# A mixture-of-experts layer with its expert loop written out, index lists read in place, and two accumulators for the scatter-adds

## The chip, the cores and the metric

The kernel runs on one core of a Trainium2 chip. The time is device microseconds of one execution; of the kernel before there are three timed runs. The profile comes from one more execution, which has a clock of its own (the span from the first instruction to the last).

## The reference

The program is one decoder layer over four sequences of 512 tokens with 512 features (2048 tokens in all):

1. `x = layernorm(x + attention(x))`, with 16 heads of 32 and a causal mask,
2. `x = layernorm(x + cross_attention(x, ctx))`, 16 heads again,
3. `x = layernorm(x + moe(x))`.

The third step is the one that the change is about. A router picks 8 of 64 experts for each token, with softmax weights that are renormalised over the 8:

```python
logits = xf @ router_weight                      # 2048 x 64
topw, topi = top_k(softmax(logits), 8); topw /= topw.sum(-1)
# each expert takes its tokens in order, 256 at most
h  = silu(xe @ gate_proj[e]) * (xe @ up_proj[e])  # 512 -> 192
ye = h @ down_proj[e]                             # 192 -> 512
out[token] += weight * ye                         # summed over a token's experts
```

## The kernel before

The kernel has three phases, each ended by a barrier of all engines.

**Attention phase.** Both attentions, one sequence after the other, by a loop over three sequences and a written-out last one. SyncE (SP) issues most copies here, above all `stack_group`, which lays the parts of Q and K side by side for the next group of heads. At the end of each sequence SP stores the normalised rows `o_sb` twice: into `xg` (in the trace `x_and_gates`; a row is 512 features and 64 gates) and into `acc` (in the trace `residual_sum`), on which the experts' results are then added. GpSimd (POOL) writes the token number of each expert's slots into the table `slot_token` by 32 small indirect stores for each sequence. Once, at the start, SP writes the rows of padding: four stores of zeros (`mask`) for each block of 128 rows (L402, L403).

**Expert phase.** 64 experts with 256 slots each (two tiles of 128, `RT` = 2), in a loop over quads (`QUAD` = 4), whose last quad is written out. For one expert:

- SP loads the weights `gu` (768 KB, L1135) and `dn` (256 and 128 KB, L1137, L1138) into one of two buffers, as soon as VectorE (DVE) is done with the buffer's last contents.
- POOL gathers the expert's 256 rows from `xg` into `xe`, one of four buffers, by two indirect copies (L1157). Their index list is first copied out of the tile `slots` into `idx` (L1153), since the column's number is a register in the loop; the copy is waited for by a semaphore.
- TensorE (PE) turns `xe` by eight transposes (`turn`, L1198), multiplies it by gate and up in three passes of high and low parts (`inner`, 36 matmuls of 256 columns, L1204), and by down (`outer`, 10 matmuls of 512 columns, L1231). The order on PE in step e is `turn(e+2)`, `inner(e+1)`, `outer(e)`.
- ScalarE (ACT) and DVE make high and low parts, silu and product. ACT writes `y` with the gate as scale (`weigh`, L1294), into one of two buffers.
- POOL adds `y` onto `acc` by two indirect accumulating copies (the scatter, L1174), with an index list copied into `scatter_idx` (L1168).

A scatter reads rows of `acc` and writes the sums back. Two experts can have the same token, so the scatter of one expert must have landed before that of the next is issued. POOL's queue holds that order; a step of it is

```python
pool.tensor_copy(scatter_idx[u % 2], slots[...]) ; pool.wait_ge(scatter_idx_ready, ...)
pool.wait_ge(y_read, ...)                      # ACT has written y
two indirect adds onto acc                     # L1174
next_gather: copy idx, wait for it, two indirect gathers for expert e + 5   # L1153, L1157
pool.wait_ge(scattered, ...)                   # this expert's scatter has landed
pool.sem_inc(added, 1)                         # L1180; weigh waits for it before it reuses y
```

All of POOL's copies are on the software queue (q0), and SP's on the hardware queue (q1).

**Final phase.** SP loads `acc` by four copies of 1 MB into `r0` to `r3` (L1407). For each sequence DVE takes the moments (`bn_stats` L1428, `bn_aggr` L1431), POOL makes the inverse deviation (L1418, L1421), DVE normalises (L1440), and SP stores (L1410).

Of the kernel before, what the change touches and what calls it, by code (L numbers as in the profile page):

```python
# [167 lines left out]
def kernel_body(nc, x, ctx_in, ln_g, ln_b, Wq, bq, Wk, bk, Wv, bv, Wo, bo, Wr, gate_up, down, out):  # L168
    xg = nc.dram_tensor("x2_and_gates", [TOK + CAP, XROW], F32).ap()
    acc = nc.dram_tensor("residual_sum", [TOK + CAP, D], F32).ap()  # L170
    table = nc.dram_tensor("slot_token", [SLOTS, 1], I32).ap()
    attention_phase(nc, x, ctx_in, ln_g, ln_b, Wq, bq, Wk, bk, Wv, bv, Wo, bo, Wr, xg, acc, table)
    expert_phase(nc, gate_up, down, xg, acc, table)
    final_phase(nc, acc, out)


def attention_phase(nc, x, ctx_in, ln_g, ln_b, Wq, bq, Wk, bk, Wv, bv, Wo, bo, Wr, xg, acc, table):
    with ExitStack() as ctx:
# [132 lines left out]
        init_stored = sem("init_stored")  # L311

        INIT_STORES = 16 * (1 + 4 * (CAP // P))
# [66 lines left out]
        def _(sp):  # L380
# [64 lines left out]

            def batch(b, last):
                for g in range(1, NC_):
                    stack_group(b, 0, g)
                stack_group(b, 1, 0, "k")
# [13 lines left out]
                for dst in (xg[bass.ds(b * S, S), 0:D], acc[bass.ds(b * S, S), :]):  # L463
# [8 lines left out]
            sp.wait_ge(init_stored, INIT_STORES)  # L472

# [566 lines left out]
QUAD = 4  # L1040


def expert_phase(nc, gate_up, down, xg, acc, table):

    with ExitStack() as ctx:
# [6 lines left out]
        slots = sb("slots", [P, P + RT], I32)  # L1054
        idx = [sb(f"idx{i}", [P, RT], I32) for i in range(4)]
        scatter_idx = [sb(f"scatter_idx{i}", [P, RT], I32) for i in range(2)]
# [5 lines left out]


# [18 lines left out]
        settled = sem("e_settled")  # L1082
# [4 lines left out]
        scattered = sem("scattered")  # L1087
        added = sem("added")
        idx_ready = sem("idx_ready")
        gates_copied = sem("gates_copied")  # L1090
        scatter_idx_ready = sem("scatter_idx_ready")
# [17 lines left out]
        def quads(eng, step):  # L1109

            with eng.Fori(0, E // QUAD - 1) as q:
                for u in range(QUAD):
                    step(q, u, False)
            for u in range(QUAD):
                step(E // QUAD - 1, u, True)

        def count(q, u, ring=1):

            return q * (QUAD // ring) + (u // ring + 1)

        def settle(eng):

            eng.sem_inc(settled, 1)

        @block.sync
        def _(sp):
            sp.dma_start(slots[:, 0:P], table.rearrange("(p n) a -> p (n a)", p=P)).then_inc(slots_loaded, 16)
            sp.wait_ge(e_const, 2)
            with sp.Fori(0, E // QUAD) as q:
                for u in range(QUAD):  # L1130
                    e = q * QUAD + u
                    i = u % 2

                    sp.wait_ge(gu_lo_done, count(q, u))
                    sp.dma_start(gu[i][:, :, :], gate_up[bass.ds(e, 1), :, :].rearrange("a (p c) n -> (a p) c n", c=NC_)).then_inc(gu_loaded[i], 16)  # L1135
                    sp.wait_ge(dn_lo_done, count(q, u))
                    sp.dma_start(dn[i][:, 0, :], down[bass.ds(e, 1), 0:P, :].rearrange("a p n -> (a p) n")).then_inc(dn_loaded[i], 16)  # L1137
                    sp.dma_start(dn[i][P - MIX:P, 1, :], down[bass.ds(e, 1), P:I, :].rearrange("a p n -> (a p) n")).then_inc(dn_loaded[i], 16)  # L1138

        @block.gpsimd  # L1140
        def _(pool):
            pool.memset(ident[:, :], 0.0).then_inc(e_const, 1)
            pool.iota(slots[:, P:P + RT], [[P, RT]], base=TOK, channel_multiplier=1)
# [4 lines left out]
            def gather(q, u):  # L1148

                i = u % 4  # L1150
                e = q * QUAD + u
# [8 lines left out]
            def next_gather(q, u):  # L1160

                pool.wait_ge(gates_copied, q * QUAD + (u + 2))
                gather(q, u + QUAD + 1)

            def step(q, u, last):
                pool.tensor_copy(scatter_idx[u % 2][:, :], slots[:, bass.ds((q * QUAD + u) * RT, RT)]).then_inc(scatter_idx_ready, 1)  # L1168
                pool.wait_ge(scatter_idx_ready, count(q, u))

                pool.wait_ge(y_read, q * QUAD + (u + 3))
                settle(pool)
# [10 lines left out]
            for u in range(QUAD):  # L1183
                gather(0, u)
            next_gather(0, -1)
            quads(pool, step)
            pool.wait_ge(gathered[0], (E // QUAD + 1) * (16 * RT))

        @block.tensor
        def _(pe):  # L1190
            def turn(q, u):

                pe.wait_ge(gathered[u % 4], (q + (u // 4 + 1)) * (16 * RT))

                pe.wait_ge(x_lo_done, q * QUAD + (u + 1))
                for t in range(RT):
                    for c in range(NC_):
                        last = nc.tensor.transpose(ps_x[:, c, t * P:(t + 1) * P], xe[u % 4][:, t, c:D:NC_], ident[:, :])  # L1198
# [8 lines left out]
            def inner(q, u):  # L1207
                i = u % 2
                pe.wait_ge(gu_lo_done, q * QUAD + (u + 1 + 2))
                pe.wait_ge(x_lo_done, q * QUAD + (u + 1 + 1))  # L1210

                pe.wait_ge(h_done, q * QUAD + (u - 1 + 2))
# [7 lines left out]
            def outer(q, u):  # L1220
                i = u % 2
                pe.wait_ge(dn_lo_done, q * QUAD + (u + 1 + 2))
                pe.wait_ge(h_lo_done, q * QUAD + (u + 1))
                pe.wait_ge(y_read, q * QUAD + (u + 2))
# [9 lines left out]
            def step(q, u, last):  # L1234
                if not (last and u + 2 >= QUAD):
                    turn(q, u + 2)
                if not (last and u + 1 >= QUAD):
                    inner(q, u + 1)
                outer(q, u)

            pe.sem_inc(gu_done, 2)
            pe.wait_ge(e_const, 2)
            turn(0, 0)
            turn(0, 1)
            inner(0, 0)
            quads(pe, step)

        @block.scalar
        def _(act):
            def high_gu(q, u):  # L1250

                i = u % 2
                act.wait_ge(gu_loaded[i], (q * 2 + (u // 2 + 1)) * 16)

                act.wait_ge(gu_done, q * QUAD + (u - 1 + 2))
                act.activation(gu_hi[i][:, :, :], gu[i][:, :, :], ACT.Copy).then_inc(gu_hi_done, 1)  # L1256

            def high_dn(q, u):
                i = u % 2
                act.wait_ge(dn_loaded[i], (q * 2 + (u // 2 + 1)) * 32)  # L1260

                act.wait_ge(y_filled, q * QUAD + (u - 1 + 2))
# [3 lines left out]
            def high_x(q, u):  # L1266
                act.wait_ge(x_turned, q * QUAD + (u + 1))
                act.wait_ge(gu_done, q * QUAD + (u - 1 + 2))
                act.activation(xT_hi[u % 2][:, :, :], ps_x[:, :, :], ACT.Copy).then_inc(x_hi_done, 1)

            def gate(q, u):

                i = u % 2
                act.wait_ge(gu_done, q * QUAD + (u + 1 + 2))
                act.wait_ge(h_done, q * QUAD + (u - 1 + 2))
# [3 lines left out]
            def high_h(q, u):  # L1279
                i = u % 2  # L1280
                act.wait_ge(h_done, q * QUAD + (u + 1 + 2))
                act.wait_ge(y_filled, q * QUAD + (u - 1 + 2))
                act.activation(h_hi[i][:, :, :], h[i][:, :, :], ACT.Copy).then_inc(h_hi_done, 1)

            def weigh(q, u):

                i = u % 2
                act.wait_ge(y_filled, q * QUAD + (u + 1 + 2))
                act.wait_ge(gates_copied, q * QUAD + (u + 1))

                act.wait_ge(added, q * QUAD + (u - 1 + 2))
                settle(act)
                for t in range(RT):
                    last = act.activation(y[i][:, t, :], ps_y[:, t, :], ACT.Identity, scale=gate_col[u % 4][:, t, :])  # L1294
                last.then_inc(y_read, 1)

            def step(q, u, last):
                if not (last and u + 2 >= QUAD):
                    high_x(q, u + 2)
# [170 lines left out]
```

## Time and profile before

| | |
|---|---|
| three timed runs | 1829.36, 1833.68 and 1835.8 us, median 1833.68 |
| span of the profiled execution | 1917.1 us (a time of its own besides the span is not recorded) |
| PE, PEld, DVE, ACT, POOL busy | 69%, 56%, 53%, 47%, 38% of the span |
| mean granted TensorE clock | 0.837 |
| moved by DMA | 231.21 MB, 121 GB/s over the span |

The busy shares are averages over the three phases: attention is the first 1160 us, the experts run from there to about 1882 us, and the rest is the final phase. The profiled execution is longer than the timed ones, so a time taken from its rows has to be brought to the scale of the timed runs.

### The profile page before, as it was taken

What the parts mean: (1) busy time and instruction counts of PE and PEld (TensorE: products, weight loads), DVE (VectorE), ACT (ScalarE), POOL (GpSimd) and SP (SyncE); (2) the same over time, 40 slices, a digit from 0 to 9 for tenths busy, and PEclk for the clock granted to TensorE, in tenths of its full rate; (3) what the DMA queues carried; (4) which work ended last, traced back from release to release, by engine and by line L of the source; (5) the groups of instructions that cost most, each with busy time, mean ns of one, the idle gap of its engine ahead of it and who ended that gap; (6) DMA issues with size and microseconds to landing.
All of it is one profiled execution on the core that took longest, in us unless ns stands there. A gap on an engine that the chain in (4) does not pass through costs nothing. (4 is left out here: it accounts for less than half of the span.)

```text
span 1917.1 us, 32325 instructions
## 1 busy us (share of the span) xinstructions
PE 1330.6 (69%) x9288; PEld 1081.0 (56%) x9288; DVE 1007.3 (53%) x2396; ACT 906.7 (47%) x2070; POOL 735.0 (38%) x822
## 2 busy tenths in 40 slices
PE   4887773877873877763877604888778888787770
PEld 3665552654552654552655503777767777677760
DVE  4554761555751546752646413656555556555543
ACT  3563740554631545622636403656555555555540
POOL 2001316102326003235013154566556666565652
PEclk9788886888785888896998756998998989898885
DMA  6222212212231203140213104887888888888866
GB/s 203 68 51 70 70 52 83 51 37 80 59 103 34 67 18 104 36 123 16 74 34 89 45 3 154 240 207 208 219 219 207 209 204 221 205 208 213 204 140 196
DMA packets 110515, 231.21 MB, mean 121 GB/s; under 512 B 26929, under 2 KB 28209, under 8 KB 110385
## 3 DMA queue, kind: packets, MB, share of 16 engines
q1 hardware_dynamic: 72656, 147.72, 25.9%
q0 software_dynamic: 37728, 81.95, 19.7%
q8 instruction: 58, 0.95, 0.2%
q14 instruction: 73, 0.59, 0.1%
HBM read 131.34 MB, written 47.91 MB: 93 GB/s over the span
## 5 line engine op out<-in xcount | busy, mean ns | idle before, releaser
L631 PE MATMUL ring<-ident,probs 128*128 128x128 f32 x1280 | 276.4, 326 | 172.0 <-ACT probs L814 124.0
L814 ACT ACTIVATE probs<-s_bank,neg_max 128x384 f32<-128x384 f32 (+3 forms) x512 | 268.0, 526 | 192.3 <-DVE neg_max L923 158.9
L631 PEld LDWEIGHTS ring<-ident,probs 128*128 128x128 f32 x1280 | 173.3, 161 | 233.6 <-issue 122.3
L1174 POOL DMA_INDIRECT residual_sum<-y,scatter_idx x128 | 243.4, 1902 | 88.8 <-POOL scatter_idx L1168 42.9
L682 PE MATMUL s_bank<-stack_k,stack_q 96*128 96x384 f32 (+3 forms) x512 | 231.8, 471 | 27.9 <-DMA stack_q<-part_q_lo 10.9
L1204 PE MATMUL ps_gu<-exT_hi,gu_hi 128*128 128x256 f32 x768 | 240.6, 313 | 0.0
L1204 PE MATMUL ps_gu<-exT_lo,gu_hi 128*128 128x256 f32 x768 | 233.2, 304 | 0.0
L1198 PE MATMUL ps_x<-eident,xe 128*128 128x128 f32 x512 | 93.7, 337 | 199.3 <-DMA xe<-x_and_gates,idx 196.8
L1204 PE MATMUL ps_gu<-exT_hi,gu_lo 128*128 128x256 f32 x768 | 231.9, 302 | 0.0
L1198 PEld LDWEIGHTS ps_x<-eident,xe 128*128 128x128 f32 x512 | 77.3, 214 | 224.4 <-issue 113.8
L1327 DVE TENSOR_TENSOR gu_lo<-gu,gu_hi 128x1536 fp32r<-128x1536 f32 x64 | 112.8, 1762 | 169.3 <-ACT gu_hi L1256 157.2
L923 DVE CUSTOM_DVE_ANT_0 s_bank<-s_bank,mask 128x128 f32<-128x128 f32 (+3 forms) x256 | 123.8, 503 | 112.8 <-PE s_bank L682 70.1
L923 DVE CUSTOM_DVE_ANT_0 s_bank<-s_bank,mask,least 128x128 f32<-128x128 f32 (+3 forms) x256 | 137.6, 555 | 73.9 <-PE s_bank L682 71.8
L822 ACT ACTIVATE probsT<-ring 128x128 f32<-128x128 f32 (+3 forms) x256 | 111.2, 434 | 125.5 <-PE ring L631 79.6
L1157 POOL DMA_INDIRECT xe<-x_and_gates,idx x130 | 138.2, 1063 | 78.8 <-POOL idx L1153 55.1
L1204 PEld LDWEIGHTS ps_gu<-exT_hi,gu_hi 128*128 128x128 f32 x768 | 166.0, 216 | 0.0
L1204 PEld LDWEIGHTS ps_gu<-exT_lo,gu_hi 128*128 128x128 f32 x768 | 164.7, 215 | 0.0
L1204 PEld LDWEIGHTS ps_gu<-exT_hi,gu_lo 128*128 128x128 f32 x768 | 163.7, 213 | 0.0
L682 PEld LDWEIGHTS s_bank<-stack_k,stack_q 96*128 96x128 f32 x512 | 119.6, 234 | 66.2 <-issue 32.4
L578 POOL DMA_INDIRECT slot_token<-ids,slot x128 | 126.1, 985 | 41.5 <-issue 37.8
L930 DVE COPY probsT<-ring 128x128 f32<-128x128 f32 (+3 forms) x256 | 124.8, 487 | 27.0 <-PE ring L631 15.4
L1256 ACT ACTIVATE gu_hi<-gu 128x1536 fp32r<-128x1536 f32 x64 | 94.9, 1482 | 64.9 <-DMA gu<-in_gate_up 64.9
(177 smaller groups left out, 2704.1 us busy)
## 6 DMA issues: line engine op xcount, KB each, us to landing
gu<-in_gate_up SPq DMA_DIRECT2D x64, 768.0 KB
stack_q<-part_q_hi SPq DMA_DIRECT2D x256, 64.0 KB, 2.1
dn<-in_down SPq DMA_DIRECT2D x64, 256.0 KB
stack_k<-part_k_hi SPq DMA_DIRECT2D x192, 64.0 KB, 2.0
stack_k<-part_k_lo SPq DMA_DIRECT2D x128, 64.0 KB, 2.0
dn<-in_down SPq DMA_DIRECT2D x64, 128.0 KB
stack_q<-part_q_lo POOLq DMA_DIRECT2D x80, 64.0 KB, 2.3
xin<-in_x SPq DMA_DIRECT2D x4, 1024.0 KB, 5.6
```

The lines of the kernel that those rows point to most:

```text
L578: pool.indirect_dma_start(table, bass.IndirectOffsetOnAxis(ap=slot8[:, t, j:j + 1], axis=0), ids[:, t:t + 1], None, bounds_check=SLOTS - 1 ...
L631: last = nc.tensor.transpose(bank[:, P * i:P * (i + 1)], src, ident[:, :])
L682: nc.tensor.matmul(s_bank[n % 4][:, 0:cols], stack["q", buf][:, j, qi * P:(qi + 1) * P], stack["k", buf][:, j, 0:cols], start=True, stop=T ...
L814: act.activation(probs[n % PROBS][:, 0:cols], s_bank[n % 4][:, 0:cols], ACT.Exp, bias=neg_max[g % 2][:, qi, j:j + 1], scale=-1.0, accum_ou ...
L822: act.activation(probsT[n % TURNED][:, 0:cols], bank[:, 0:cols], ACT.Copy).then_inc(free, 1)
L923: dve.tensor_tensor_reduce(s, s, mask[:, S - cols:S], -SCALE, first, ALU.add, ALU.min, neg_max[g % 2][:, qi, j:j + 1]).then_inc(maxed, 1)
L930: dve.tensor_copy(probsT[n % TURNED][:, 0:cols], bank[:, 0:cols]).then_inc(free, 1)
L1157: pool.indirect_dma_start(xe[i][:, t, :], None, xg, bass.IndirectOffsetOnAxis(ap=idx[i][:, t:t + 1], axis=0)).then_inc(gathered[i], 16)
L1174: pool.indirect_dma_start(acc, bass.IndirectOffsetOnAxis(ap=scatter_idx[u % 2][:, t:t + 1], axis=0), y[u % 2][:, t, :], None, compute_op=A ...
L1198: last = nc.tensor.transpose(ps_x[:, c, t * P:(t + 1) * P], xe[u % 4][:, t, c:D:NC_], ident[:, :])
L1204: last = nc.tensor.matmul(dst, s, m, start=(n == 0), stop=(n == len(ops) - 1))
L1327: dve.tensor_tensor(gu_lo[i][:, :, :], gu[i][:, :, :], gu_hi[i][:, :, :], ALU.subtract).then_inc(gu_lo_done, 1)
```

## The change

- The loop over quads is gone: all 64 experts are written out on every engine, with constant semaphore counts and addresses.
- The index lists are read straight from the tile `slots`; `idx`, `scatter_idx`, their copies and the waits for them are gone.
- There are two accumulators, `acc[0]` for even experts and `acc[1]` for odd ones. POOL issues a scatter when ACT has written `y` and the scatter of two experts before has landed; it no longer waits for the scatter that it has just issued. `weigh` waits on the same count itself.
- `acc[0]` begins as the normalised rows, as before; `acc[1]` is set to zero in the attention phase (`zero_second`, 1 MB for each sequence in two copies by SP), and its padding rows at the start (four more stores).
- The final phase loads both (8 MB instead of 4) and adds them: two tiles of each sequence on DVE, two on POOL.

```diff
-    acc = nc.dram_tensor("residual_sum", [TOK + CAP, D], F32).ap()
+    acc = [nc.dram_tensor(f"residual_sum{i}", [TOK + CAP, D], F32).ap() for i in range(2)]
...
-                for dst, width in ((xg, XROW), (acc, D)):
+                for dst, width in ((xg, XROW), (acc[0], D), (acc[1], D)):
...
+            def zero_second(b):
+                rows = acc[1][bass.ds(b * S, S), :].rearrange("(t p) d -> p t d", p=P)
+                for cols in (slice(0, S - P), slice(S - P, D)):
+                    width = cols.stop - cols.start
+                    sp.dma_start(rows[:, :, cols], mask[:, 0:width].unsqueeze(1).to_broadcast([P, NT, width])).then_inc(zero_stored, 16)
+
             def batch(b, last):
                 for g in range(1, NC_):
                     stack_group(b, 0, g)
+                zero_second(b)
                 stack_group(b, 1, 0, "k")
...
-            sp.wait_ge(e_const, 2)
-            with sp.Fori(0, E // QUAD) as q:
...
+            for e in range(E):
+                i = e % 2
+                if e >= 2:
+                    sp.wait_ge(gu_lo_done, e - 1)
+                sp.dma_start(gu[i][:, :, :], gate_up[e, :, :].rearrange("(p c) n -> p c n", c=NC_)).then_inc(gu_loaded[i], 16)
...
-                settle(pool)
-                pool.tensor_copy(idx[i][:, :], slots[:, bass.ds(e * RT, RT)]).then_inc(idx_ready, 1)
-                pool.wait_ge(idx_ready, count(q, u))
-                settle(pool)
+                if e >= 4:
+                    pool.wait_ge(gates_copied, e - 3)
                 for t in range(RT):
                     pool.indirect_dma_start(xe[i][:, t, :], None, xg,
-                                            bass.IndirectOffsetOnAxis(ap=idx[i][:, t:t + 1], axis=0)).then_inc(gathered[i], 16)
+                                            bass.IndirectOffsetOnAxis(ap=slots[:, e, t:t + 1], axis=0)).then_inc(gathered[i], 16)
...
+            def scatter(e):
+                pool.wait_ge(y_read, e + 1)
+                if e >= 2:
+                    pool.wait_ge(scattered[e % 2], (e // 2) * (16 * RT))
                 for t in range(RT):
-                    pool.indirect_dma_start(acc, bass.IndirectOffsetOnAxis(ap=scatter_idx[u % 2][:, t:t + 1], axis=0),
-                                            y[u % 2][:, t, :], None, compute_op=ALU.add).then_inc(scattered, 16)
-                if not last:
-                    next_gather(q, u)
-
-                pool.wait_ge(scattered, (q * QUAD + (u + 1)) * (16 * RT))
-                pool.sem_inc(added, 1)
+                    pool.indirect_dma_start(acc[e % 2], bass.IndirectOffsetOnAxis(ap=slots[:, e, t:t + 1], axis=0),
+                                            y[e % 2][:, t, :], None, compute_op=ALU.add).then_inc(scattered[e % 2], 16)
...
+            for e in range(AHEAD_X):
+                gather(e)
+            for e in range(E):
+                scatter(e)
+                if e + AHEAD_X < E:
+                    gather(e + AHEAD_X)
...
-                act.wait_ge(added, q * QUAD + (u - 1 + 2))
+                if e >= 2:
+                    act.wait_ge(scattered[e % 2], (e // 2) * (16 * RT))
...
+                for dst, src in ((r[b], acc[0]), (more[b], acc[1])):
+                    sp.dma_start(dst[:, :, :], src[b * S:(b + 1) * S, :].rearrange("(t p) d -> p t d", p=P)).then_inc(loaded[b], 16)
...
+            def join(b):
+                pool.wait_ge(loaded[b], 32)
+                for t in range(NT // 2, NT):
+                    pool.tensor_tensor(r[b][:, t, :], r[b][:, t, :], more[b][:, t, :], ALU.add).then_inc(f_joined, 1)
...
-                dve.wait_ge(loaded[b], 16)
+                dve.wait_ge(loaded[b], 32)
+                for t in range(NT // 2):
+                    dve.tensor_tensor(r[b][:, t, :], r[b][:, t, :], more[b][:, t, :], ALU.add)
+                dve.drain()
                 for t in range(NT):
+                    if t >= NT // 2:
+                        dve.wait_ge(f_joined, b * (NT // 2) + (t - NT // 2 + 1))
                     dve.bn_stats(stats[:, b, t, :], r[b][:, t, :])
```

The remaining lines of the diff give `turn`, `inner`, `outer` and the steps of ACT and DVE the plain index `e` in place of quad and place in it; their order and their arithmetic stay. `AHEAD_X` is 5, as far ahead as the gather was before.

## Rows read from the trace of the kernel before

**Rows 1.** Waits, whole run: who waited for whom, us in total, times, longest.
```profile
PE ps_x L1198 <- DMA xe<-x_and_gates,idx: 196.8, 57, 67.5
POOL scatter_idx L1168 <- DMA residual_sum<-y,scatter_idx: 116.0, 54, 4.0
```

**Rows 2.** Windows: stretch, its length, busy us (instructions) of each engine, clock, DMA share, GB/s.
```profile
0.00:1100.00 1100.00, 774.65 (x5799) 573.36 (x5800) 575.57 (x1734) 507.35 (x1489) 269.15 (x389) 0.83 0.25 68
20.00:40.00 20.00, 18.42 (x72) 14.50 (x72) 10.66 (x11) 7.90 (x11) 5.04 (x4) 1.00 0.52 169
1196.00:1840.00 644.00, 514.68 (x3231) 470.12 (x3229) 380.18 (x541) 372.16 (x541) 392.37 (x355) 0.90 0.83 212
1204.00:1219.00 15.00, 13.67 (x94) 12.16 (x92) 12.40 (x19) 12.12 (x19) 8.27 (x9) 1.00 0.98 259
1172.00:1178.00 6.00, 1.95 (x8) 1.58 (x8) 0.70 (x1) 0.11 (x1) 4.05 (x6) 0.50 1.03 362
```

**Rows 3.** Timeline of ACT, the instructions of line 1294 (start, us).
```profile
1196.16 1.25 ACT L1294 ACTIVATE y<-ps_y,gate_col 128x512 f32<-128x512 f32 x2
1203.68 1.25 ACT L1294 ACTIVATE y<-ps_y,gate_col 128x512 f32<-128x512 f32 x2
...
1492.28 1.25 ACT L1294 ACTIVATE y<-ps_y,gate_col 128x512 f32<-128x512 f32 x2
```

**Rows 4.** Timeline through one step of POOL, and at the end of the expert phase.
```profile
1499.96 1.63 POOL L1174 DMA_INDIRECT residual_sum<-y,scatter_idx  x1 [0.94 <-POOL scatter_idx L1168]
...
1502.90 0.76 POOL L1153 COPY idx<-slots 128x2 int32 x1
1504.55 2.33 POOL L1157 DMA_INDIRECT xe<-x_and_gates,idx  x1 [0.88 <-POOL idx L1153]
...
1510.95 0.18 POOL L1168 COPY scatter_idx<-slots 128x2 int32 x1 [2.79 <-DMA residual_sum<-y,scatter_idx]
...
1858.00 1.56 POOL L1174 DMA_INDIRECT residual_sum<-y,scatter_idx  x1 [0.82 <-POOL scatter_idx L1168]
1865.10 0.19 POOL L1168 COPY scatter_idx<-slots 128x2 int32<-128x2 int32 x1 [3.69 <-DMA residual_sum<-y,scatter_idx]
1865.19 1.26 ACT L1294 ACTIVATE y<-ps_y,gate_col 128x512 f32<-128x512 f32 x2 [6.85 <-POOLq L1180]
1874.24 1.55 POOL L1174 DMA_INDIRECT residual_sum<-y,scatter_idx  x1 [0.82 <-POOL scatter_idx L1168]
```

**Rows 5.** DMA queues, 1196 to 1840 us: packets, MB, share of 16 engines.
```profile
q0 software_dynamic: 26432, 65.75, 47.6%
q1 hardware_dynamic: 22080, 70.79, 35.7%
```

**Rows 6.** Instruction queue on the page, and PE's waits at loop ends, 1300 to 1800 us.
```profile
q8 instruction: 58, 0.95, 0.2%
...
PEld ps_x L1198 <- issue: 39.4, 12, 6.3
```

**Rows 7.** Timeline of SP: two issues in a row in the attention phase.
```profile
108.05 4.96 SPq L443 DMA_DIRECT2D stack_q<-part_q_hi  x8
123.48 2.41 SPq L443 DMA_DIRECT2D stack_k<-part_k_hi  x4
```

**Rows 8.** Final phase: timeline rows, the hardware queue in 1886 to 1900 us, and groups by form.
```profile
1886.86 2.88 SPq L1407 DMA_DIRECT2D r<-residual_sum  x4
1892.50 2.47 DVE L1428 BATCH_NORM_STATS2 fstats<-r 128x6 f32<-128x512 f32 x4 [36.27 <-DMA r<-residual_sum]
1907.74 3.87 DVE L1440 TENSOR_SCALAR r<-r,fmv,frstd 128x512 f32<-128x512 f32 x8
...
q1 hardware_dynamic: 2102, 4.18, 85.9%
...
L1333 DVE TENSOR_TENSOR dn_lo<-dn,dn_hi 128x512 fp32r<-128x512 f32 x64 | 44.3, 693 | 0.9
L542 POOL TENSOR_TENSOR o_sb<-o_sb,x 128x512 f32<-128x512 f32 x16 | 20.3, 1267 | 1.3
```

More of the change, by code:

```diff
@@ L1052, in sem @@
             return ctx.enter_context(nc.semaphore(name))
-        slots = sb("slots", [P, P + RT], I32)
-        idx = [sb(f"idx{i}", [P, RT], I32) for i in range(4)]
-        scatter_idx = [sb(f"scatter_idx{i}", [P, RT], I32) for i in range(2)]
+        slots = sb("slots", [P, E, RT], I32)
         xe = [sb(f"xe{i}", [P, RT, XROW]) for i in range(4)]
@@ L1086, in expert_phase @@
         gathered = [sem(f"gathered{i}") for i in range(4)]
-        scattered = sem("scattered")
-        added = sem("added")
-        idx_ready = sem("idx_ready")
+        scattered = [sem(f"scattered{i}") for i in range(2)]
         gates_copied = sem("gates_copied")
-        scatter_idx_ready = sem("scatter_idx_ready")
         gu_hi_done = sem("gu_hi_done")
@@ L1107, in expert_phase @@
         block = ctx.enter_context(nc.Block())
[L1109 to L1123, printed above, removed]
         @block.sync
         def _(sp):
-            sp.dma_start(slots[:, 0:P], table.rearrange("(p n) a -> p (n a)", p=P)).then_inc(slots_loaded, 16)
-            sp.wait_ge(e_const, 2)
-            with sp.Fori(0, E // QUAD) as q:
[L1130 to L1138, printed above, removed]
+            sp.dma_start(slots[:, :, :], table.rearrange("(p e t) a -> p e (t a)", p=P, t=RT)).then_inc(slots_loaded, 16)
+            for e in range(E):
[4 more added lines that the diff above has]
+                if e >= 2:
+                    sp.wait_ge(dn_lo_done, e - 1)
+                sp.dma_start(dn[i][:, 0, :], down[e, 0:P, :]).then_inc(dn_loaded[i], 16)
+                sp.dma_start(dn[i][P - MIX:P, 1, :], down[e, P:I, :]).then_inc(dn_loaded[i], 16)
         @block.gpsimd
@@ L1189, in _, with turn @@
+            pool.wait_ge(slots_loaded, 16)
+            for e in range(AHEAD_X):
[4 more added lines that the diff above has]
+                    gather(e + AHEAD_X)
+            for i in range(2):
+                pool.wait_ge(scattered[i], (E // 2) * (16 * RT))
         @block.tensor
         def _(pe):
-            def turn(q, u):
-                pe.wait_ge(gathered[u % 4], (q + (u // 4 + 1)) * (16 * RT))
-                pe.wait_ge(x_lo_done, q * QUAD + (u + 1))
+            def turn(e):
+                pe.wait_ge(gathered[e % 4], (e // 4 + 1) * (16 * RT))
+                if e >= 1:
+                    pe.wait_ge(x_lo_done, e)
@@ L1232, in outer @@
                 last.then_inc(y_filled, 1)
[L1234 to L1241, printed above, removed]
-            pe.wait_ge(e_const, 2)
[L1243 to L1246, printed above, removed]
+            pe.wait_ge(e_const, 2)
+            turn(0)
@@ L1248, in _ @@
+            turn(1)
+            inner(0)
+            for e in range(E):
+                if e + 2 < E:
+                    turn(e + 2)
+                if e + 1 < E:
+                    inner(e + 1)
+                outer(e)
         @block.scalar
         def _(act):
[L1250 to L1255, printed above, removed]
-                act.activation(gu_hi[i][:, :, :], gu[i][:, :, :], ACT.Copy).then_inc(gu_hi_done, 1)
@@ L1293, in weigh @@
+            def weigh(e):
+                act.wait_ge(y_filled, e + 1)
+                act.wait_ge(gates_copied, e + 1)
+                if e >= 2:
+                    act.wait_ge(scattered[e % 2], (e // 2) * (16 * RT))
                 for t in range(RT):
-                    last = act.activation(y[i][:, t, :], ps_y[:, t, :], ACT.Identity, scale=gate_col[u % 4][:, t, :])
+                    last = act.activation(y[e % 2][:, t, :], ps_y[:, t, :], ACT.Identity, scale=gate_col[e % 4][:, t, :])
@@ L1295, in weigh @@
                 last.then_inc(y_read, 1)
-            def step(q, u, last):
-                if not (last and u + 2 >= QUAD):
-                    high_x(q, u + 2)
-                if not (last and u + 1 >= QUAD):
-                    gate(q, u + 1)
-                    high_dn(q, u + 1)
-                    high_h(q, u + 1)
-                weigh(q, u)
-                if not (last and u + 3 >= QUAD):
-                    high_gu(q, u + 3)
-            act.sem_inc(y_filled, 2)
-            act.sem_inc(added, 2)
@@ L1310, in _ @@
[L1310 to L1320 removed]
+            act.wait_ge(e_const, 2)
+            high_gu(0)
+            high_x(0)
+            high_dn(0)
+            high_gu(1)
+            high_x(1)
+            gate(0)
+            high_h(0)
@@ L1322, in _, with low_gu @@
+            high_gu(2)
+            for e in range(E):
+                if e + 2 < E:
+                    high_x(e + 2)
+                if e + 1 < E:
+                    gate(e + 1)
+                    high_dn(e + 1)
+                    high_h(e + 1)
+                weigh(e)
+                if e + 3 < E:
+                    high_gu(e + 3)
         @block.vector
         def _(dve):
-            def low_gu(q, u):
-                i = u % 2
-                dve.wait_ge(gu_hi_done, q * QUAD + (u + 1))
+            def low_gu(e):
+                i = e % 2
+                dve.wait_ge(gu_hi_done, e + 1)
@@ L1348, in product, with low_h @@
                 last.then_inc(h_done, 1)
-            def low_h(q, u):
-                i = u % 2
-                dve.wait_ge(h_hi_done, q * QUAD + (u + 1))
+            def low_h(e):
+                i = e % 2
+                dve.wait_ge(h_hi_done, e + 1)
                 dve.tensor_tensor(h_lo[i][:, :, :], h[i][:, :, :], h_hi[i][:, :, :], ALU.subtract).then_inc(h_lo_done, 1)
-            def step(q, u, last):
-                if not (last and u + 2 >= QUAD):
-                    low_x(q, u + 2)
-                if not (last and u + 1 >= QUAD):
-                    product(q, u + 1)
-                    low_dn(q, u + 1)
-                    low_h(q, u + 1)
-                if not (last and u + 3 >= QUAD):
-                    low_gu(q, u + 3)
-            dve.sem_inc(gu_lo_done, 2)
-            dve.sem_inc(dn_lo_done, 2)
-            dve.sem_inc(h_done, 2)
-            dve.sem_inc(x_lo_done, 1)
-            low_gu(0, 0)
-            low_x(0, 0)
-            low_dn(0, 0)
-            low_gu(0, 1)
-            low_x(0, 1)
-            product(0, 0)
-            low_h(0, 0)
-            low_gu(0, 2)
-            quads(dve, step)
+            low_gu(0)
+            low_x(0)
+            low_dn(0)
+            low_gu(1)
+            low_x(1)
+            product(0)
+            low_h(0)
+            low_gu(2)
+            for e in range(E):
+                if e + 2 < E:
+                    low_x(e + 2)
+                if e + 1 < E:
+                    product(e + 1)
+                    low_dn(e + 1)
+                    low_h(e + 1)
+                if e + 3 < E:
+                    low_gu(e + 3)
 def final_phase(nc, acc, out):
@@ L1389, in final_phase @@
         r = [sb(f"r{b}", [P, NT, D]) for b in range(B)]
+        more = [sb(f"more{b}", [P, NT, D]) for b in range(B)]
         stats = sb("fstats", [P, B, NT, 6])
```

138 lines of the change are left out of this document (63 added, 75 removed).

## The prediction

> **What bounds the kernel now.** I first read the windows, to see which engine fills which stage. In the attention phase DMA is a quarter busy. In the expert phase, 1196 to 1840 us, no engine is full: PE 514.68 us of 644, POOL 392.37, DMA at 0.83 [rows 2]. So something makes the others wait, and the waits come next. PE's first matmul of a step, the transposes of a gathered tile, waits for the gather: 196.8 us, of which 67.5 us is the phase's first, so 129.3 us in 56 waits. POOL waits 116.0 us for a scatter that it has issued itself [rows 1].
>
> The timeline of one POOL step says how the two hang together. The scatter is issued at 1499.96 us and has landed at 1510.95, and the next can be issued only then. Between lie the index copy (0.76 us, then 0.88 us until its semaphore is seen) and the gather that PE will want [rows 4]. These steps lie end to end, with no gap in which POOL could catch up: `y` of this expert was written from 1492.28 to 1493.5 us [rows 3], 6.4 us before its scatter was issued. (The first `y` is at 1196.16 us; the one at 1492.28 is the 29th, the scatter at 1499.96 the 29th too.) POOL is late, so the gather behind its scatter is late, so PE waits. From 1196.16 to 1840 us there are 60 experts at 644 / 60 = 10.7 us. When gathers lay ready, at the start, an expert took 7.52 us [rows 3]; that is PE's own pace at clock 1.00 [rows 2]. The end of the phase shows the chain bare: with no weights and no gathers in flight a scatter still takes 1858.00 to 1865.10 = 7.1 us, the next two follow by 8.1 us each, and ACT waits 6.85 us to write the last `y` [rows 4].
>
> **The change, term by term.** The sum is made against the span of 1917.1 us; the median of the timed runs is 1833.68, or 0.9565 of it, and I scale the result by that, since no row says where the 83 us lie.
>
> *The wait for the own scatter, the index copies and their semaphores go.* POOL's issue for one expert is then two scatter and two gather instructions, about 1.6 + 1.6 + 1.0 + 1.0 us with gaps of 0.3: 6.4 us, up to 1.3 more where an issue stretches (2.33 us in [rows 4]). That is under PE's 7.5, so POOL no longer sets the pace. Next is DMA. From 1196 to 1840 us both queues together took 47.6 + 35.7 = 83.3% of 16 engines [rows 5], that is 536.6 us of work for 60 experts, 8.9 us each. This is more than PE's 7.5, so DMA takes over, and the question is how full it can be kept. Where many gathers and weights were queued the share was 1.03, and from 1204 to 1219 us, with scatters, gathers and weights together, 0.98 [rows 2]. With a scatter always queued behind a scatter I take 0.95, nearer to these rows than to the present 0.83, since weights have only two buffers. 536.6 / 0.95 = 564.8 us, a gain of **79.2 us**. Bounds: 0.98 gives 96, 0.92 gives 61.
>
> What is late next: PE's wait for the gather should become short, 9.4 − 7.5 = 1.9 us an expert at most, and the weights, now issued some 9 us before they are wanted, get tight.
>
> A page of the Trainium skill speaks against this: "DMA: Bandwidth & Descriptors", section "Issuing engines are not separate DMA queues", says that copies of all issuers run on the same 16 engines and interleave, so that issuing more at once saves only issue time. By that rule taken strictly, the gain would be nothing if the present share were already the ceiling; the stretch at 0.98 says that it isn't. It is the third rival below.
>
> *The tail.* From the `y` of 1840 us three experts are left. PE's pace gives the last `y` at 1840 + 3 × 7.5 = 1862.5, and its scatter lands 1.3 + 7.1 us later, at 1871; before, the last scatter was issued at 1874.24 and landed about 7.1 us later, 1881 [rows 4]. Gain **10 us** (8 if the phase stays limited by the scatter).
>
> *The start.* The first gather needs no index copy, about 1.6 us by the copy and semaphore of a step [rows 4], of which I take **1 us**, since the gathers then queue behind weights. Bounds 0 and 1.6.
>
> *Unrolled code.* It has to be fetched. In the first 1100 us PE ran 11,599 recorded instructions; the whole run fetched 58 packets of the larger kind, so at least 200 instructions a packet. The expert phase's 60 experts are 6,460 such instructions [rows 2, 6], 64 are 6,900, or some 35 packets of 0.95 / 58 MB = 0.57 MB. With the other engines' perhaps 0.9 MB beside 137 MB, or 0.6% of 536 us: **+3 us**. What goes is PE's idle at the loop's end, 39.4 us over 12 ends, 3.3 us each [rows 6]. I count that at nothing: at the other steps PE waits about as long for the gather, so the gather covers it; without that cover it would be 15 × 3.3 = 50 us.
>
> *Zeros for the second accumulator.* 4 MB in the attention phase, where DMA is 0.25 busy [rows 2]. They are issued between two groups where SP idles from 113.0 to 123.48 us [rows 7]; 1 MB at the 362 GB/s of [rows 2] is 2.9 us. Nothing; with that gap gone 4 × 2.9 = 12 us. The four more padding stores at the start are 0.6 us of SP each by [rows 7], 2.4 us, in front of the last weight and the context. PE is busy 18.42 of the 20 us after them [rows 2], so I take **+1 us**, between 0 and 2.4.
>
> *The final phase.* The first sequence lands 1892.50 − 1886.86 = 5.6 us after issue. Twice the bytes: 4.18 MB took 85.9% of 14 us = 12.0 us [rows 8], so 3.0 us more for the first MB. DVE then adds two tiles of 128x512 for each sequence, 8 × 0.69 = 5.5 us; POOL's two adds, 2 × 1.27 us, run beside DVE's adds and its first two `bn_stats` (2 × 0.69 + 2 × 0.62 = 2.6 us) and are hidden, barely. DVE ran without a break to 1911.6 us [rows 8], so 3.0 + 5.5 = **+9 us**. By the data it comes out alike: all 8 MB are there some 12 us later than 4 were, at about 1912, and the last sequence's 8 us of work and the store follow. Bounds 5.5 (loads hidden) and 17.5 (12.0 + 5.5, nothing hidden).
>
> Sum: 1917.1 − 79.2 − 10 − 1 + 3 + 1 + 9 = 1839.9 us, times 0.9565 = **1760 us**.
>
> **The rivals.**
>
> 1. *DMA packs tighter.* At the 1.03 of [rows 2] the stretch takes 521.0 us: sum 1796, or **1718 us**. For it: a scatter alone leaves the engines idle while it waits for its rows, and more would be queued. Against: no long stretch with scatters reached it.
> 2. *DMA stays ragged.* Weights wait for DVE, gathers for `y`, and the share comes only to 0.88: 609.8 us, sum 1885, **1803 us**.
> 3. *No gain in the stretch.* The 16 engines are full in effect at 0.83; a scatter issued earlier waits longer in the ring. Only the tail, the start and the debits are left: 1917.1 − 10 − 1 + 3 + 1 + 9 = 1919, **1836 us**. For it: a scatter under load takes 11.0 us and alone 7.1 [rows 4], so the engines do make it wait. Against: the 0.98.
> 4. *Slower, by instruction fetch.* In the loop PE's code is fetched once; written out, PE needs some 35 packets through rings that are now full. Each can cost the 3.3 us of a loop's end plus the 3.9 us by which load lengthens a scatter, 7.2 us. DMA's pace covers two experts' 1.9 us a packet, 3.7 us; the rest is 35 × 3.5 = 122 us: sum 1962, **1877 us**. It decides from about 3.7 + 77 / 35 = 5.9 us a packet. Against: the attention phase runs straight code at full PE pace, and packets could be fetched well ahead.
>
> **How the numbers follow.** The forecast has 0.58, rivals 1 and 2 have 0.14 each, rival 3 has 0.06, rival 4 has 0.07, and 0.01 is left. The likeliest case's own range, with shares 0.92 to 0.98 and the final phase's bounds, is 1740 to 1785 us. The range reaches over rivals 1 and 2 with a few us for their own small terms: 1712 to 1812 us; 3 and 4 are left out. 0.3% is 5.5 us, about what the three runs' spread lets one tell. Faster: 0.58 + 0.14 + 0.14 = 0.86. Rival 3 falls inside 0.3% mostly: same 0.06. Slower: 0.08.
>
> **What would show it.** The steps of `y` fall from 10.7 us to about 9.4 with a DMA share near 0.95 over the stretch; POOL's waits name ACT's `y`, no longer the scatter; the `y`-to-scatter lag of 6.4 us is gone. PE's wait for `xe` falls from 129 us to well under half. The last scatter follows the last `y` at once. The final phase is 44 us instead of 35. PE idling on "issue" in the expert phase would speak for rival 4; a share that stays near 0.83 with the same step, for rival 3; waits for `gu` on ACT, for rival 2. The prediction is wrong if a scatter gets so much slower beside another that 536.6 us of DMA work is no longer the work.

## The result, and the profile after

The changed kernel takes 1682.66 us (median of four runs, 1672.47 to 1686.17) beside 1831.52 us of the kernel before (median of four): a ratio of 0.918, 95% interval 0.9144 to 0.9215. The forecast was 1760 us with a range of 1712 to 1812, so the direction was right and the gain, 149 us, was twice the 74 us that the forecast gives.

In the execution from which [rows 1 to 8] come, the attention phase is 90 us longer than in a second profile of the same kernel (`before_again`, span 1826.9 us; its first `y` is at 1106.2 us, not at 1196.2). The comparisons below use this second profile, whose expert and final phases agree with the first.

A step is the time from one expert's `y` to the next. Windows of the expert phase, the kernel before (second profile), then the changed kernel (columns as in [rows 2]):

```profile
1106.00:1566.00 460.00, 365.36 (x2331) 334.25 (x2330) 275.37 (x391) 270.89 (x392) 281.57 (x255) 0.92 0.84 213
```

```profile
1113.70:1597.70 484.00, 454.72 (x3167) 416.40 (x3166) 364.26 (x526) 357.83 (x528) 347.99 (x234) 1.00 1.01 277
```

DMA goes from 213 to 277 GB/s. PE is 94% busy, at clock 1.00 instead of 0.92. The waits of the changed kernel, whole run, answer [rows 1]:

```profile
POOL residual_sum L1141 <- ACT y L1254: 107.1, 64, 14.6
ACT gu_hi L1217 <- DMA gu<-in_gate_up: 100.3, 41, 61.9
PE ps_x L1162 <- DMA xe<-x_and_gates,slots: 67.9, 4, 66.2
```

POOL waits for `y`, no longer for its own scatter. Without the phase's first wait, PE's matmuls wait 1.7 us for a gather where it was 129.3. New is ACT's wait for the weights: 100.3 us in 41 waits, of which the first is 61.9, so 38 us in 40 waits (in the first profile of the kernel before, 64.9 us with a longest of 62.6). The timeline of POOL through one step, beside [rows 4]:

```profile
1404.46 1.62 POOL L1141 DMA_INDIRECT residual_sum<-y,slots  x1 [2.51 <-ACT y L1254]
1406.39 2.40 POOL L1141 DMA_INDIRECT residual_sum<-y,slots  x1 [0.31 <-issue]
1409.10 1.01 POOL L1133 DMA_INDIRECT xe<-x_and_gates,slots  x1 [0.30 <-DVE gate_col L1295]
1410.41 1.04 POOL L1133 DMA_INDIRECT xe<-x_and_gates,slots  x1 [0.30 <-issue]
1411.97 1.62 POOL L1141 DMA_INDIRECT residual_sum<-y,slots  x1 [0.52 <-ACT y L1254]
```

The step is 7.5 us here, and the scatter goes out as soon as `y` is there: 0.27 to 0.28 us after its end in all 64 steps, where the median of the kernel before is 10 us (the 6.4 us of the prediction's step is one of its shortest). The first `y` of the phase and its end, from the timeline:

```profile
1113.73 1.25 ACT L1254 ACTIVATE y<-ps_y,gate_col 128x512 f32<-128x512 f32 x2
...
1628.30 1.26 ACT L1254 ACTIVATE y<-ps_y,gate_col 128x512 f32<-128x512 f32 x2 [4.45 <-PE ps_y L1196]
1629.84 1.55 POOL L1141 DMA_INDIRECT residual_sum<-y,slots  x1 [2.32 <-ACT y L1254]
...
1642.04 0.38 SPq L1361 DMA_DIRECT2D r<-residual_sum  x1
```

From the first to the last of 64 `y` are 514.6 us, 8.17 us a step (514.6 / 63). Set beside the second profile of the kernel before, by the same four marks:

| stretch, us | before | after | difference | forecast |
|---|---|---|---|---|
| start to first `y` | 1106.2 | 1113.7 | +7.5 | 0 (−1 + 1), and fetch +3 spread later |
| first to last `y` | 668.9 | 514.6 | −154.3 | −79 and part of the tail |
| last `y` to the first load of the final phase | 21.8 | 13.7 | −8.1 | the rest of −10 |
| final phase | 30.0 | 42.6 | +12.6 | +9 |
| span | 1826.9 | 1684.6 | −142.3 | −77 before scaling |

So the surprise is in the second row.

### The profile page after: what moved, and what is told of

It reads as the page before. It is cut to its first block and busy times, and to the rows that moved or that the text cites. A ratio compares the mean times of both kernels' runs of the same rounds, so it can differ in the third digit from the quotient of the medians.

```text
span 1684.6 us, 30684 instructions
## 1 busy us (share of the span) xinstructions
PE 1280.7 (76%) x9288; PEld 1035.1 (61%) x9288; DVE 1009.1 (60%) x2404; ACT 900.6 (53%) x2070; POOL 702.0 (42%) x698
## 5 line engine op out<-in xcount | busy, mean ns | idle before, releaser
L1141 POOL DMA_INDIRECT residual_sum<-y,slots x128 | 240.4, 1878 | 126.6 <-ACT y L1254 107.1
L1168 PE MATMUL ps_gu<-exT_hi,gu_hi 128*128 128x256 f32 x768 | 223.5, 291 | 0.0
L1168 PE MATMUL ps_gu<-exT_hi,gu_lo 128*128 128x256 f32 x768 | 218.2, 284 | 0.0
L1168 PE MATMUL ps_gu<-exT_lo,gu_hi 128*128 128x256 f32 x768 | 218.1, 284 | 0.0
L1133 POOL DMA_INDIRECT xe<-x_and_gates,slots x128 | 141.5, 1106 | 42.5 <-issue 28.0
L1162 PE MATMUL ps_x<-eident,xe 128*128 128x128 f32 x512 | 78.0, 297 | 98.4 <-DMA xe<-x_and_gates,slots 67.9
L1168 PEld LDWEIGHTS ps_gu<-exT_hi,gu_hi 128*128 128x128 f32 x768 | 149.0, 194 | 0.1
L1217 ACT ACTIVATE gu_hi<-gu 128x1536 fp32r<-128x1536 f32 x64 | 95.0, 1485 | 100.4 <-DMA gu<-in_gate_up 100.3
L1168 PEld LDWEIGHTS ps_gu<-exT_lo,gu_hi 128*128 128x128 f32 x768 | 148.3, 193 | 0.0
L1168 PEld LDWEIGHTS ps_gu<-exT_hi,gu_lo 128*128 128x128 f32 x768 | 148.0, 193 | 0.0
L1162 PEld LDWEIGHTS ps_x<-eident,xe 128*128 128x128 f32 x512 | 68.7, 211 | 118.4 <-issue 99.5
```

The source lines that it names most:

```text
L1133: pool.indirect_dma_start(xe[i][:, t, :], None, xg, bass.IndirectOffsetOnAxis(ap=slots[:, e, t:t + 1], axis=0)).then_inc(gathered[i], 16)
L1141: pool.indirect_dma_start(acc[e % 2], bass.IndirectOffsetOnAxis(ap=slots[:, e, t:t + 1], axis=0), y[e % 2][:, t, :], None, compute_op=ALU. ...
L1168: last = nc.tensor.matmul(dst, s, m, start=(n == 0), stop=(n == len(ops) - 1))
```

## The experiments

Two theories were set against each other first. **A**: the wait for the landing of POOL's own scatter set the pace. **B**: the index copies, their semaphores and the loop did. Then two on what sets the new pace: **D**, the DMA engines, and **P**, PE.

**before_again.** No edit.

> The kernel before, profiled once more. The profile on which the prediction rests spans 1917.1 us, the timed runs take about 1832. In it the first y of the experts is 82.4 us later than in the profile of the changed kernel, and PE stands idle for 17.4 and 7.2 us at the head of each further sequence, where the changed kernel does not. If this belongs to that one execution: a span near 1835 us, with the first y near 1114 us and no such gaps, and the expert phase at 10.6 us a step as before. If it belongs to the program: a span near 1917 us again.

It took 1828.81 us with a span of 1826.9, and its first `y` comes at 1106.2 us. The span on its page, then the waits of PE's weight loads (PEld) for transposes in the attention phase:

```profile
span 1826.9 us, 32325 instructions
```

```profile
PEld ring L631 <- issue: 95.1, 108, 2.9
```

In the first profile that group has 132.3 us with a longest of 17.6, and this row:

```profile
328.33 0.68 PE L631 MATMUL ring<-ident,probs 128*128 128x128 f32 x2 [17.40 <-issue]
```

That group is 37 of the 90 us. The stalls are not in the second execution, so they belonged to the first; what caused them is not known. The expert phase is the same in both: 669.0 and 668.9 us from first to last `y`.

**ordered.** The changed kernel with the old order between scatters:

```diff
             def scatter(e):
                 pool.wait_ge(y_read, e + 1)
-                if e >= 2:
-                    pool.wait_ge(scattered[e % 2], (e // 2) * (16 * RT))
+                if e >= 1:
+                    pool.wait_ge(scattered[(e - 1) % 2], ((e - 1) // 2 + 1) * (16 * RT))
```

> The changed kernel, but each scatter is issued only when the one just before it has landed, as in the kernel before; unrolled code, index lists in place and both accumulators stay. Theory A (the wait for the landing set the pace): a step is then a landing, 7.1 us bare and 11 us under load, and 0.5 us to issue the next; 9.5 to 10.5 us instead of 8.2, so 1683 + 63 x 1.3 to 2.3 = 1765 to 1830 us. Theory B (the index copies, their semaphores and the loop set POOL's pace): 1683 to 1695 us.

1795.22 us (ratio 0.9763, 0.97 to 0.9825), a step of 9.97 us. POOL's waits over 480 us of the expert phase name it:

```profile
POOL residual_sum L1141 <- DMA residual_sum<-y,slots: 161.6, 47, 5.7
```

Theory A's range holds the time. The order alone costs 112 us in the unrolled kernel. Unrolling with the index lists in place, without the second accumulator's freedom, gains only the 42 us from 1837 to 1795 (32 to 55 by the interval), with the second accumulator's debits already paid.

**loop_two.** The kernel before with two accumulators alone (and their zeros and sum); the loop and the index copies stay:

```diff
+                if not isinstance(q, int) or q * QUAD + u >= 2:
+                    pool.wait_ge(scattered[u % 2], q * (QUAD // 2 * 16 * RT) + (u // 2) * (16 * RT))
                 pool.tensor_copy(scatter_idx[u % 2][:, :], slots[:, bass.ds((q * QUAD + u) * RT, RT)]).then_inc(scatter_idx_ready, 1)
...
-                    pool.indirect_dma_start(acc, ...
+                    pool.indirect_dma_start(acc[u % 2], ...
...
-                pool.wait_ge(scattered, (q * QUAD + (u + 1)) * (16 * RT))
-                pool.sem_inc(added, 1)
...
-            with eng.Fori(0, E // QUAD - 1) as q:
+            for u in range(QUAD):
+                step(0, u, False)
+            with eng.Fori(1, E // QUAD - 1) as q:
```

> The kernel before with two accumulators alone: the loop over quads (the first quad written out too), the index copies and their waits stay. Theory A: POOL's step is its issue time in the changed kernel, 6.4 to 7.4 us, and 2.0 to 2.8 us for the two copies and their semaphores, about 9.2 us; 1683 + 63 x 1.0 = 1746 us, 1720 to 1770. Theory B: most of the gain is missing, 1790 to 1830 us.

1748.81 us (0.9517, 0.9463 to 0.957), a step of 9.08 us where theory A said 9.2. The second accumulator gains 88 us by itself.

**copies.** The changed kernel with the index copies put back (into tiles with a column for each expert):

```diff
+                pool.tensor_copy(idx[:, e, :], slots[:, e, :]).then_inc(idx_ready, 1)
+                pool.wait_ge(idx_ready, e + 1)
...
+                pool.tensor_copy(scatter_idx[:, e, :], slots[:, e, :]).then_inc(scatter_idx_ready, 1)
+                pool.wait_ge(scatter_idx_ready, e + 1)
```

> The changed kernel, unrolled and with two accumulators, but with the index copies and their semaphores back. Theory A: POOL's step grows by 2.0 to 2.8 us over 6.4 to 7.4 us, to about 9.2 us, so it comes out near the version with the loop: 1710 to 1750 us. Theory B: 1740 to 1800 us. If POOL's spare time covers the copies: 1683 us.

1675.42 us (0.9119, 0.9099 to 0.914): no loss at all, and a miss for both theories' ranges; only the last sentence held. The copies as such cost nothing here, so the 73 us between this kernel and `loop_two` belong to the loop and what comes with it: counts and addresses in registers, and a semaphore increment (`settle` in the code) that stands ahead of each gather and scatter there and is missing in `copies`. The rows of ACT's `y` and of POOL show how. In `loop_two`:

```profile
1400.60 1.61 POOL L1186 DMA_INDIRECT residual_sum<-y,scatter_idx  x1 [0.88 <-POOL scatter_idx L1180]
...
1403.51 1.20 POOL L1163 COPY idx<-slots 128x2 int32 x1
1404.53 1.25 ACT L1306 ACTIVATE y<-ps_y,gate_col 128x512 f32<-128x512 f32 x2
1405.58 1.31 POOL L1167 DMA_INDIRECT xe<-x_and_gates,idx  x1 [0.87 <-POOL idx L1163]
...
1408.18 0.84 POOL L1180 COPY scatter_idx<-slots 128x2 int32 x1
1409.91 1.61 POOL L1186 DMA_INDIRECT residual_sum<-y,scatter_idx  x1 [0.88 <-POOL scatter_idx L1180]
```

And in `copies`:

```profile
1407.59 0.76 POOL L1136 COPY idx<-slots 128x2 int32<-128x2 int32 x1
1408.62 1.01 POOL L1139 DMA_INDIRECT xe<-x_and_gates,idx  x1 [0.27 <-POOL idx L1136]
...
1410.15 1.25 ACT L1262 ACTIVATE y<-ps_y,gate_col 128x512 f32<-128x512 f32 x2
1411.16 0.48 POOL L1143 COPY scatter_idx<-slots 128x2 int32<-128x2 int32 x1
1412.19 1.62 POOL L1149 DMA_INDIRECT residual_sum<-y,scatter_idx  x1 [0.55 <-POOL scatter_idx L1143]
```

In the loop 0.87 us pass between a copy and the issue that uses it, and 0.88 us for the other; with constants 0.27 and 0.55, where the 0.55 has the wait for `y` in it. Whether the registers or the semaphore increment take this time was not tried. POOL's step is 9.3 us in the first extract, and POOL is late: `y` ends at 1405.78 us and its scatter is issued at 1409.91, 4.1 us later (median over the 64 steps 4.55 us). So POOL sets the pace of 9.1 us there. In `copies` it does not: `y` ends at 1411.40 us and the scatter follows 0.8 us later, and over all 64 steps the lag stays between 0.75 and 0.85 us, although the row names the index copy as what ended last. POOL follows `y` there as it does in the changed kernel, whose POOL time has 107 us to spare (its wait for `y`, above). That is the room in which the copies go unseen.

**after_again.** The changed kernel once more, as anchor of the next three.

> The changed kernel once more, as the anchor of this group: 1683 us, between 1672 and 1690, with steps of 8.2 us.

1682.7 us (0.9152, 0.9112 to 0.9192), 8.19 us a step.

**half_gu.** From the third expert on, half of the gate and up weights:

```diff
+                cs = slice(0, NC_ if e < 2 else NC_ // 2)
-                sp.dma_start(gu[i][:, :, :], gate_up[e, :, :].rearrange("(p c) n -> p c n", c=NC_)).then_inc(gu_loaded[i], 16)
+                sp.dma_start(gu[i][:, cs, :], gate_up[e, :, :].rearrange("(p c) n -> p c n", c=NC_)[:, cs, :]).then_inc(gu_loaded[i], 16)
```

> The changed kernel, but from the third expert on SP loads only half of gu (384 of 768 KB; the other half of the tile keeps what was loaded for the first two experts, so the weights are wrong). That is 17% of the 2240 KB that an expert moves. Theory D (the changed kernel's step of 8.2 us is set by the 16 DMA engines, which are at 1.01): the step falls to PE's own 7.5 us, 63 x 0.66 = 42 us less, 1640 to 1650 us. Theory P (PE, 94% busy in the stretch, and its small waits set the step): 1675 to 1690 us.

1646.92 us (0.8963, 0.8927 to 0.8998), 7.58 us a step, in the range of theory D. PE is then full: the window of the same phase, under it the software queue in it.

```profile
1109.00:1569.00 460.00, 458.18 (x3249) 428.47 (x3249) 373.85 (x543) 368.45 (x543) 363.25 (x238) 1.00 0.99 248
```

```profile
q0 software_dynamic: 26633, 66.13, 65.8%
```

**two_passes.** A third of PE's products with gate and up left out:

```diff
-                ops = [(s, m) for s_hi, s_lo, m_hi, m_lo in pairs for s, m in ((s_hi, m_hi), (s_hi, m_lo), (s_lo, m_hi))]
+                ops = [(s, m) for s_hi, s_lo, m_hi, m_lo in pairs for s, m in ((s_hi, m_hi), (s_hi, m_lo))]
```

> The changed kernel without the third pass of the products with gate and up (low part of the weights times high part of the rows): 12 of 36 matmuls of 256 columns less for each expert, 12 x 0.118 = 1.4 us of PE, with all DMA kept. Theory D: the step stays at 8.2 us, 1670 to 1685 us. Theory P: 63 x 1.4 = 88 us less, about 1595 us.

1675.92 us (0.9125, 0.9066 to 0.9184). The interval includes no gain over the anchor, and the step is 8.03 us with PE busy for 378.88 of 460 us:

```profile
1107.00:1567.00 460.00, 378.88 (x2362) 340.39 (x2362) 350.69 (x507) 341.67 (x508) 329.11 (x225) 0.94 1.01 279
```

This is in theory D's range again, and far from theory P's 1595 us: with 1.4 us of PE work less for each expert the step falls by 0.16, and DMA moves 279 GB/s beside the anchor's 276.

The two runs do not tell two readings of D apart: that the 16 engines move all they can, or that each load of weights comes late by the kernel's own order. In that order SP issues the `gu` of the next expert behind a `dn` that waits for DVE. From the changed kernel, SP's wait over the whole run and rows of SP and ACT through two steps; then the `gu` loads of `after_again` over 460 us, with the median from issue to landing (the last figure, us):

```profile
SPq L1118 <- DVE dn_lo L1288: 422.1, 62, 14.4
...
1412.00 1.49 ACT L1217 ACTIVATE gu_hi<-gu 128x1536 fp32r<-128x1536 f32 x1 [0.30 <-DMA gu<-in_gate_up]
1412.96 0.58 SPq L1115 DMA_DIRECT2D gu<-in_gate_up  x1
...
1419.25 0.33 SPq L1118 DMA_DIRECT2D dn<-in_down  x1
...
1420.14 0.58 SPq L1115 DMA_DIRECT2D gu<-in_gate_up  x1
1421.47 1.49 ACT L1217 ACTIVATE gu_hi<-gu 128x1536 fp32r<-128x1536 f32 x1 [1.85 <-DMA gu<-in_gate_up]
...
gu<-in_gate_up SPq DMA_DIRECT2D x56, 768.0 KB, 8.3
```

The `gu` issued at 1412.96 is the one for which ACT waits until 1421.47. From the start of `gu_hi` at 1412.00, by way of DVE and the `dn`, to the issue of a later `gu` at 1420.14 are 8.1 us, and a `gu` lands 8.3 us after its issue: 16.4 us for a chain that spans two steps, an estimate of 8.2 us a step, as measured. In `half_gu` the landing takes 6.2 us, and the chain is shorter than PE's work; in `two_passes` it takes 8.0 us, and the step stays. So late weights would fit these runs as well as full engines do. A run in which `gu` does not stand behind `dn`, or with a third weight buffer, would decide; none was made.

**no_second_side.** The debits of the second accumulator left out:

```diff
-                zero_second(b)
...
-                for dst, width in ((xg, XROW), (acc[0], D), (acc[1], D)):
+                for dst, width in ((xg, XROW), (acc[0], D)):
...
-                for dst, src in ((r[b], acc[0]), (more[b], acc[1])):
+                for dst, src in ((r[b], acc[0]),):
...
-                for t in range(NT // 2):
-                    dve.tensor_tensor(r[b][:, t, :], r[b][:, t, :], more[b][:, t, :], ALU.add)
-                dve.drain()
```

> The changed kernel without the debits of the second accumulator: it is not zeroed, its padding rows are not written, and the final phase neither loads nor adds it (the odd experts are therefore missing from the sum). The scatters still alternate between the two. By the profiles, the final phase is 12.4 us longer in the changed kernel and the attention phase 7.5 us; if both are the second accumulator's, 1663 us, 1655 to 1672. If the attention phase's part is only the spread between executions: 1671 us.

1666.77 us (0.9069, 0.9032 to 0.9105), 16 us less than the anchor. By the four marks, the final phase is 29.8 us instead of the anchor's 42.7, 12.9 less; the first `y` comes at 1108.3 instead of 1109.9 us, and the step is 8.13 instead of 8.19, 3.5 us in all. So the sum at the end is nearly the whole debit. The attention phase's 7.5 us of the table are mostly the spread between executions: the first `y` lies at 1107.5 to 1115.3 us in the six profiles of unrolled kernels with the same attention phase, and without the zeros it lies within that range.

## Why the prediction was wrong, step by step

**What bounded the kernel before: right.** POOL's chain over its own scatter set the pace. Putting only that order back costs 112 us, and the wait that then ends last is the landing. The lag between `y` and scatter falls from 10 us (median) to 0.28.

**What takes over: right in kind, as far as shown.** The prediction said DMA, and PE's 7.5 us behind it. With 17% fewer bytes the step falls to 7.58 us, and with less PE work it hardly moves. Whether the engines themselves are the limit stays open (above). The prediction's sign of rival 2, ACT's waits for `gu`, did appear (38 us), but not with that rival's low share of DMA.

**How much DMA allows: here it failed.** The term that failed is 536.6 / 0.95 = 564.8 us for 60 experts; measured are 60 × 8.17 = 490 us. These 75 us are nearly all of the 77 by which the forecast missed. It took the present busy time of the engines ("that is 536.6 us of work for 60 experts, 8.9 us each") as work that stays, and 0.95 of the engines as the most that can be used. Both were off. The share rose to 1.00. And a share of busy time isn't work: the same bytes took fewer busy microseconds. Windows of 460 us, the software queue in `before_again`:

```profile
q0 software_dynamic: 18862, 46.90, 48.2%
```

and in `after_again`:

```profile
1109.00:1569.00 460.00, 430.05 (x3004) 394.96 (x3003) 344.97 (x499) 338.26 (x499) 329.06 (x221) 1.00 1.00 276
```

```profile
q0 software_dynamic: 24627, 61.25, 55.3%
```

That is 0.482 × 460 / 46.90 = 4.73 us of 16 engines for a MB before and 4.15 after. In `half_gu` it is 4.58 again (0.658 × 460 / 66.13). That kernel shows that a share near 1 need not mean full engines: it moves 248 GB/s at a share of 0.99, while the anchor moves 276 at 1.00, and it is PE that limits it. `loop_two`, which POOL limits, is another: 248 GB/s at 0.97. The software queue there, then in `ordered`, again over 460 us:

```profile
q0 software_dynamic: 22069, 54.84, 58.6%
q0 software_dynamic: 20160, 50.15, 47.8%
```

A MB costs 4.92 us in `loop_two`, with two scatters allowed in flight, and 4.38 in `ordered`, with one. So the cost does not follow from the number of scatters in flight alone. That busy time contains waiting is one reading of this; what the engines wait for is in no trace here.

Over both queues the busy time of a MB fell from 0.84 / 213 to 1.00 / 276, by 8%, so the 536.6 us would have been some 493. With the two corrections the step is 8.9 × 0.92 / 1.00 = 8.2 us; that restates the measured 276 GB/s and is no check of it. Why a MB costs less in the changed kernel stays open. The first rival ("packs tighter", 1718 us, a chance of 0.14) had the fuller engines, with 1.03 even more than was measured, but kept the 536.6 us, and so stayed above the 1683 us measured. The prediction's last sentence named the assumption, but only in the direction in which it would have hurt.

**The rule against the change.** "DMA: Bandwidth & Descriptors" of the Trainium skill, section "Issuing engines are not separate DMA queues", says that all issuers' copies share the same 16 engines. No run contradicts it, and none here shows that the engines are full. The rule did not stand against this gain, since the kernel before moved 23% less than the changed one (213 against 276 GB/s).

**The loop.** The prediction counted the loop's end at nothing, since the gather covered it, and asked only whether the changed POOL stays under PE's 7.5 us; it does, as POOL waits for `y` in every step. It put no price on the loop beside a second accumulator. There the loop keeps POOL at 9.1 us a step, and the time at 1749 us. The two parts of the change nearly add: from 1837 us the second accumulator alone gains 88 us, unrolling alone 42, in a run that pays the 16 us of debits for nothing, so some 58 us without them (an estimate). Together that is 146 us beside the 155 of both, and the gap of 9 is about as large as the intervals.

**Scaling.** The factor of 0.9565 spread the 83 us between span and timed runs over everything; they lay in the attention phase. It cost 3 us here (1839.9 − 83.4 = 1756.5 instead of 1760): the factor takes 4% off a forecast change of 77 us, so it could not cost much.

**The debits.** The final phase cost 12.6 us where 9 was forecast. The first load came 8.2 us after its issue, as said. What was missed is that DVE and POOL slow each other when both add:

```profile
1650.20 2.36 DVE L1391 TENSOR_TENSOR r<-r,more 128x512 f32<-128x512 f32 x2 [26.15 <-DMA more<-residual_sum]
1650.26 3.43 POOL L1374 TENSOR_TENSOR r<-r,more 128x512 f32<-128x512 f32 x2 [8.10 <-DMA more<-residual_sum]
...
1661.30 3.77 DVE L1408 TENSOR_SCALAR r<-r,fmv,frstd 128x512 f32<-128x512 f32 x4
...
1665.00 1.28 DVE L1391 TENSOR_TENSOR r<-r,more 128x512 f32<-128x512 f32 x2
...
1669.19 1.88 DVE L1408 TENSOR_SCALAR r<-r,fmv,frstd 128x512 f32<-128x512 f32 x4
```

Two adds take DVE 2.36 us beside POOL's adds and 1.28 us alone; four normalisations 3.77 beside them and 1.88 alone. The four pairs of adds (2.36 + 2.36 + 1.28 + 1.28 = 7.3), the slow normalisation (1.9 more) and 2.6 us for the load make 11.8 of the 12.6.

**Instruction fetch (rival 4): did not happen.** 25 packets of the larger instruction kind were fetched in 487 us of the expert phase, 0.3% of DMA's share, and 18 of the 63 steps took 7.53 us or less, PE's own pace.

**Tail and zeros.** The last `y` to the final phase fell by 8.1 us, as forecast; the zeros cost little, as forecast.

## What to carry to other kernels

A DMA share is not a measure of work: the same bytes took 8% less busy time in the changed kernel, and a share near 1 was seen in kernels that PE or POOL limits. A floor should come from the best GB/s that the trace shows for a like mix, and be given as an upper bound on the time. Here the 259 GB/s of [rows 2] and the 136.54 MB of [rows 5] would have given 136.54 / 60 / 259, or 8.8 us a step, still above the 8.2 measured. When a wait is taken out of a serial chain, price the rest of that chain on its own engine too; here the loop, if kept, would have held back 66 us of the gain. And profile the same kernel twice before a span that differs from the timed runs is scaled away.

## What was not expected of the hardware

- A MB of the indirect copies showed 4.73 us of busy time of 16 engines in the kernel before and 4.38 in `ordered`, both with one scatter allowed in flight; with two it was 4.15 in the changed kernel, 4.58 in `half_gu` and 4.92 in `loop_two`.
- In the loop, 0.87 us passed on GpSimd between an index copy and the indirect copy that uses it, 0.27 us in the unrolled kernel, where no semaphore increment stands between them and the counts are constants.
- DVE's add of 128x512 took 1.18 us beside GpSimd's adds and 0.64 us alone, and GpSimd's 1.72 us against the 1.27 us of [rows 8].
